# A product of constants on TensorE ahead of the wait for VectorE's sums, in 11 of 18 slots

**Profiler page.** One profiled execution on the slowest core, in us unless ns is written; L12 is line 12 of the kernel. 1 busy time (PEld: TensorE's weight loads), 2 busy tenths in 40 slices (PEclk: granted clock), 3 DMA queues, 4 the chain that ended last, 5 costly groups with the idle time before them and its releaser, 6 DMA issues.

```text
span 3102.1 us, 52425 instructions
## 1 busy us (share of the span) xinstructions
PE 2566.0 (83%) x10240; PEld 1297.5 (42%) x10240; DVE 2245.4 (72%) x8933; ACT 1868.6 (60%) x4482; POOL 2191.9 (71%) x2311
## 2 busy tenths in 40 slices
PE   7788888888888888888888888888888888888855
PEld 3444444444444434444434444434444444444322
DVE  2477768777777767768777777777767777688776
ACT  3566656666665656656666565666656666566633
POOL 0667776777677676776777777677776777767776
PEclk9999889999998989988999998999989998899965
DMA  1777777878777787877878877788877878778886
GB/s 30 219 222 243 247 232 230 252 242 252 241 237 236 240 249 237 255 225 234 249 241 254 250 220 245 231 249 249 250 219 235 248 245 248 230 228 251 250 248 184
DMA packets 366825, 725.05 MB, mean 234 GB/s; under 512 B 41933, under 2 KB 206694, under 8 KB 366566
## 3 DMA queue, kind: packets, MB, share of 16 engines
q0 software_dynamic: 184320, 604.13, 64.2%
q1 hardware_dynamic: 182246, 118.67, 12.5%
HBM read 621.83 MB, written 100.81 MB: 233 GB/s over the span
## 4 chain that ended last, share of the span: by engine, by line
PE 52%; DVE 23%; issue 13%; ACT 6%; DMA 2%; POOL 2%; DVEq 2%; ACTq 0%; POOLq 0%
PE gramian L700 13%; PE conv L671 12%; PE acc L710 10%; DVE partial L643 9%; PE turned L663 7%; DVE summed L643 5%; PE side L733 4%; ACT partial L312 3%; ACT relu L325 2%; DMA patch<-patches,idx 2%; POOL patch L293 2%; PE small L725 1%; DVE check L455 1%; PE side L683 1%; DVE a_stats L591 1%
## 5 line engine op out<-in xcount | busy, mean ns | idle before, releaser
L293 POOL DMA_INDIRECT patch<-patches,idx x2304 | 2191.2, 951 | 895.1 <-issue 574.4
L643 DVE SCALAR_TENSOR_TENSOR partial<-patch,weight,partial 128x128 f32<-128x128 f32 x4608 | 1345.5, 347 | 579.0 <-ACT partial L312 572.4
L663 PE MATMUL turned<-ident,summed 128*128 128x128 f32 x2304 | 587.7, 325 | 480.5 <-DVE summed L643 453.9
L312 ACT ACTIVATE partial<-patch,weight 128x128 f32<-128x128 f32 x2304 | 709.3, 356 | 135.3 <-DMA patch<-patches,idx 97.3
L671 PE MATMUL conv<-sample,wconv 128*128 128x512 f32 x1152 | 696.6, 691 | 0.0
L663 PEld LDWEIGHTS turned<-ident,summed 128*128 128x128 f32 x2304 | 314.7, 145 | 885.4 <-DVE summed L643 625.3
L643 DVE SCALAR_TENSOR_TENSOR summed<-patch,weight,partial 128x128 f32<-128x128 f32 x2304 | 678.7, 338 | 0.1
L320 ACT ACTIVATE sample<-turned 128x512 f32<-128x512 f32 x576 | 339.9, 590 | 561.0 <-PE turned L663 558.4
L700 PE MATMUL gramian<-xg 128*128 128x512 f32 x1024 | 620.1, 691 | 25.8 <-ACT relu L325 21.8
L710 PE MATMUL acc<-sim,tT 128*128 128x512 f32 x1024 | 548.2, 618 | 5.2 <-ACT sim L328 2.7
L325 ACT ACTIVATE relu<-gramian 128x512 f32<-128x512 f32 x512 | 304.0, 594 | 116.9 <-PE gramian L700 113.4
(11 more groups left out here) (80 smaller groups left out, 1468.9 us busy)
## 6 DMA issues: line engine op xcount, KB each, us to landing
patches<-xT SPq DMA_DIRECT2D x128, 640.0 KB
patch<-patches,idx POOLq DMA_INDIRECT x2304, 3.7
x_in<-x_dram SPq DMA_DIRECT2D x32, 512.0 KB, 5.5
out_dram<-result SPq DMA_DIRECT2D x64, 256.0 KB, 3.9
wconv<-w_conv_dram SPq DMA_DIRECT2D x1, 576.0 KB, 3.8
wpred<-w_pred_dram SPq DMA_DIRECT2D x1, 135.0 KB, 2.8
grid<-grid_dram SPq DMA_DIRECT2D x1, 72.0 KB, 2.7
shift<-shift_dram SPq DMA_DIRECT2D x1, 72.0 KB, 2.5
```

What stands on the lines that cost most here:

```text
L293: nc.gpsimd.indirect_dma_start(patch[:, g % RING, j, :], None, tables[par], bass.IndirectOffsetOnAxis(ap=idx[:, par, col:col + 1], axis=0) ...
L312: last = nc.scalar.activation(partial[:, g % 2, j, :], patch[:, g % RING, j, 0:P], ACT.Copy, scale=weight[:, par, 0, col:col + 1])
L643: nc.vector.scalar_tensor_tensor(out=summed[:, g % SUMS, j, :] if c == 3 else partial[:, g % 2, j, :], in0=patch[:, g % RING, j, c * P:(c ...
L663: last = nc.tensor.transpose(turned[:, j * P:(j + 1) * P], summed[:, g % SUMS, j, :], ident[:])
```

**Timings so far.**

- median of 3 runs: 3096.24 us
- the profiled execution: its time, its span: 3103.99 us, 3102.1 us
- mean granted TensorE clock: 0.903
- PE busy: 2566.0 us, 83%
- PEld busy: 1297.5 us, 42%
- DVE busy: 2245.4 us, 72%
- ACT busy: 1868.6 us, 60%
- POOL busy: 2191.9 us, 71%
- mean DMA rate: 234 GB/s
- chain that ended last, largest shares: PE 52%, DVE 23%, issue 13%, ACT 6%

**Computes.**

```python
x = x + L0(gn(x), conv_w, conv_b)
x = x + L1(gn(x), w_conv, w_p, b_p, w_m, b_m, w_ad, b_ad)

def L0(x, conv_w, conv_b):                    # x: 32, 128, 1024
    xn = x / max(norm over channels, 1e-8)
    sim = relu(einsum('bcq,bck->bqk', xn, xn)) ** 2
    t = einsum('oc,bck->bok', conv_w, x) + conv_b
    return einsum('bqk,bck->bcq', sim, t)

def L1(x, ...):                               # deformable 3 x 3 convolution, 9 taps
    offset, m, ad = three 3 x 3 convolutions of x (18, 9 and 3 channels)
    p = position of each pixel and tap, from offset and ad
    x_off = sum over 4 corners of g_corner * gather(x_pad, corner of p)   # bilinear
    x_off = x_off * m * (2 * ad - 1) * 2
    return conv2d(x_off arranged as 96 x 96, w_conv, stride 3)
```

**Patch.** In `turn`, between the wait for the copy of the slot before and the wait for VectorE's first sum, TensorE multiplies `ident` by `wconv`, both constant in SBUF, into `turned`. In slots 6 and 7 the product fills the bank (512 columns), in nine others half of it (256 columns). The transposes that follow overwrite the bank, and nobody reads the product. Slots 4, 5, 9, 10, 11, 14 and 15 have none.

```diff
+FILL_HALF = (0, 1, 2, 3, 8, 12, 13, 16, 17)
+FILL_WHOLE = (6, 7)
...
             def turn(i, g):
                 q = NG * i + g
                 need(pe, group_copied, q)
+                if g in FILL_WHOLE:
+                    nc.tensor.matmul(turned[:], ident[:], wconv[:, 0:GROUP, :], start=True, stop=True)
+                if g in FILL_HALF:
+                    nc.tensor.matmul(turned[:, 0:CHUNK], ident[:], wconv[:, 0:2, :], start=True, stop=True)
                 for j in range(GROUP):
                     pe.wait_ge(partial_sums, 3 * GROUP * q + 2 * GROUP + j + 1)
                     last = nc.tensor.transpose(turned[:, j * P:(j + 1) * P], summed[:, g % SUMS, j, :], ident[:])
```

**Predicted.** No single engine bounds it: PE, DVE and ACT hand slots round a ring beside GpSimd's gathers. Gain of 2 to 3 us an image less half of 1.3 us nets 1.5 to 2, 50 to 60 us: 3048 us, range 3005 to 3098.

**Outcome.** The edit saved 1.4% of the run time.

The kernel with the change takes 3050.97 us (median of 4 runs, 3038.61 to 3059.22), the kernel before beside it 3097.69 us: a ratio of 0.9858, interval 0.9833 to 0.9883.

What follows compares the result with a forecast made beforehand.

Steps and rivals of the forecast that it cites:

- the mechanism and the direction: Fills remove TensorE's idleness and with it the low clock in the products behind; kernel faster, chance 0.73.
- 1.5 to 2 net for all stretches together: Net gain in us an image over all low-clock stretches, after the fills' own cost; 50 to 60 us in all.
- That the gathers limit the kernel: GpSimd's 72 gathers an image take 90 us; its spare idle time leaves about 115 us, so nothing under about 2985 us.
- the cost of the low clock in slot 7: Slot 7: 2.6 us over three products, mostly becoming a wait for VectorE; 0.7 us of it counted as gain.
- the low stretches after slots 15, 0 and 6: Low clock there as in slot 7; with slot 7's 0.7 us, all low stretches give 2 to 3 us an image.
- The prediction's way to a slower kernel: Half fills too short for long waits (3.45 us in slot 0), fills of 3, 8, 16 delay: about 3137 us; slower 0.12.
- The cost that the prediction gave to the fills of slots 3, 8 and 16 together: No wait hides these three fills, 1.3 us an image; half of that counted as standing on the path.

**Why the prediction was right, and where it mis-sized a term.**

**The main cause.** The two whole fills, in slots 6 and 7, keep TensorE at its high clock. With them alone the kernel took 3048.85 us (0.9816 of before), with the nine half fills alone 3095.56 us (0.9978). With one-column products in slots 6 and 7, in the same place and of about the same duration as the whole fills (1.03 against 1.10 us), it took 3099.68 us at a mean clock of 0.902, so neither the occupation of TensorE nor the delay helps. What the wide fill gives is a level of the clock: the wide products behind it take 1.02 us at a granted clock of 1.00 (2.4 GHz) in place of up to 1.92 at 0.50 (1.2 GHz), and the stretch from the pixel norms of slot 5 to slot 9 shrinks from 21.7 to 19.4 us in the mean over 27 images. An estimate: 2.3 us times 32 is 74 us, more than the measured 47; the late gathers took back the rest.

**Right: the mechanism and the direction; the size in part by luck.** The prediction held that the fills take idle time and the low clock away, forecast 3048 us, and the kernel took 3050.97. That the sum comes so close is luck, as two errors offset each other: slots 6 and 7 alone gave 2.3 us an image where it counted 1.5 to 2 net for all stretches together, and the gathers, for which it took nothing off a gain of 50 to 60 us, took back an estimated 27 to 36 us (74 or 83 less 47). That the gathers limit the kernel was right in kind: GpSimd's 72 gathers of 1.25 us are 90 us of each turn, so a faster ring runs into them. With one gather in four left out in six slots, the fills brought 83 us in place of 47 (3077.76 to 2995.0 us); with the full gathers ScalarE's waits for gathered tiles rose from 97.3 to 132.2 us, and the stretch from TensorE's small transposes of slot 12 to those of slot 14, 10.0 us before the change, took 10.8 to 14.8 us in 4 of 27 images (10.4 in the mean). With lighter gathers and fills it was 10.0 again.

**Wrong: where the gain lies.** The prediction put the cost of the low clock in slot 7 at 2.6 us, counted only 0.7 of it, since a wait for VectorE's sums would swallow the rest, and made up 2 to 3 us an image with the low stretches after slots 15, 0 and 6. In fact slots 6 and 7 gave 2.3 us, and the half fills of the other slots nothing measurable in sum. The mis-sized term is slot 7's. Its cost was smaller, 1.8 us (from its transposes to slot 8's the mean was 5.79 us before and 3.97 with the two whole fills alone), and most of it came off: 1.4 us in the changed kernel (4.40), where slot 8 has a fill of its own. In one turn, read from the timelines of both kernels, the two parts are 1.27 us behind slot 7's transposes (5.66 to 4.39) and 1.37 between slot 6's and slot 7's (6.39 to 5.02); the second part is 0.9 us in the mean, as in 8 of 27 images the clock had held through slot 6 before the change too. In this second part the wait for the sums swallowed nothing, since the sums themselves waited for TensorE: VectorE's `vareps` stands in its program ahead of slot 7's last sums and reads a small product that TensorE makes behind slot 6's slow convolution. Before the change VectorE idled 1.25 us there (26.6 us over all images), after it not at all (3.5 us), and in both kernels slot 7's transposes began 1.9 us after `vareps`. That this loop carries the 1.37 us is read from the two timelines, and the wait followed the clock in the runs (33.5 us with the one-column products in slots 6 and 7, 3.6 with the whole fills alone); no run cut the loop.

**Partly right: the half fills.** The prediction's way to a slower kernel was that half fills are too short to hold the clock in a long wait. That is what happened in the changed kernel where the gathers came late. Its timeline of PE, slot 13, with a half fill and then a wait of 1.97 us:

```profile
1641.25 0.70 PE L666 MATMUL turned<-wconv,ident 128*128 128x256 f32 x2 [0.45 <-ACT sample L322]
1643.92 1.54 PE L669 MATMUL turned<-ident,summed 128*128 128x128 f32 x4 [1.97 <-DVE summed L645]
1645.25 1.92 PE L706 MATMUL gramian<-xg 128*128 128x512 f32 x2
1646.96 1.92 PE L677 MATMUL conv<-sample,wconv 128*128 128x512 f32 x2
```

The stretches after slots 15, 0 and 2 stayed low in many images: their wide products took over 1.2 us in the mean in 23, 13 and 22 of 29 images before the change, and in 14, 12 and 17 of 28 after it. The half fills did raise the mean clock, to 0.926 alone, and the time did not follow: with them alone the time from slot 0's transposes to slot 3's fell by 0.8 us in the mean, and the one in slot 8 cost 0.4 us an image, as it stood behind slow products with no wait to hide in. Together with the whole fills that cost came back before slot 9 but for 0.1 us. The cost that the prediction gave to the fills of slots 3, 8 and 16 together, some 20 us, is not settled: without them the kernel took 3042.53 us against 3050.97, with intervals of the ratio that touch (0.9762 to 0.984 and 0.9833 to 0.9883).

**What stays open.** Nearly every second turn of the loop is longer, after the change by 3 to 11 us, and with the lighter gathers and the fills still by 3 to 5 (some 88 and 93 us). Gathers that take too long are therefore hardly its only cause. With lighter gathers and no fills GpSimd even waited 17 times, about once in two turns, for VectorE's `frac`, a step of the positions:

```profile
POOL patch L295 <- DVE frac L551: 217.6, 17, 18.3
```

So a late start of the gathers may have its part; no run took it apart.

**What to carry to other kernels.**

A product that nobody reads can pay when it stands in a wait of TensorE and the wide products behind it run at the low clock on the path; ask of each place whether its stretch of the turn gets shorter, since the mean clock is no guide (0.926 with no gain, 0.943 with all of it). A wait for another engine does not mean that TensorE's speed is free there: look whether that engine waits for a small product of TensorE queued behind the slow ones. Before counting a gain, work out what the next stream needs for a turn (here 72 gathers of 1.25 us), since it takes back what exceeds it.

**What the runs showed of the hardware.**

- The granted clock fell to its lower level with no wait above 1.95 us near by, and not always inside a wait: before the change, slot 6's wait for sums of 1.30 us ended at 1554.28, the clock was 1.00 through the four transposes and 0.50 from about 1555.9, in the gramian product behind them, and the convolution product took 1.92 us. It was back at 1.00 from about 1559.2, while TensorE idled for slot 7's sums, and fell again at about 1562.6, behind slot 7's transposes. In slot 13 after the change it fell inside the wait of 1.97 us, at about 1643.4.
- The same wait does not always end the same way. In another turn of the kernel before, slot 6 has the same wait and the clock held:

```profile
2181.04 1.23 PE L663 MATMUL turned<-ident,summed 128*128 128x128 f32 x4 [1.30 <-DVE summed L643]
2182.11 1.04 PE L700 MATMUL gramian<-xg 128*128 128x512 f32 x2
2182.99 1.02 PE L671 MATMUL conv<-sample,wconv 128*128 128x512 f32 x2
```

- One-column products did not hold the clock: after 1.93 us of them without a gap, the next wide products took 1.69 and 1.92 us.
- A float32 product one column wide occupied TensorE for about 0.23 us at the high clock (eight instructions of four products in 0.95 us), against 0.86 us from the start of one of 512 columns to the start of the next: 512 times the columns for less than four times the time.
